# Opening expert blocks and tail of a two-layer vision tower: one-hots in parts, later table, uneven tail chunks, another reciprocal root

**Trace summary.** The page is one execution under the profiler, slowest core; times in us unless marked ns, Lnnn a source line. Parts: engine busy times, 40 slices in busy tenths (PEclk is TensorE's granted clock), DMA queues, the critical chain, the costliest instruction groups (busy, mean ns, idle before and its releaser), DMA issues.

```text
span 299.1 us, 5551 instructions
## 1 busy us (share of the span) xinstructions
PE 259.8 (87%) x1677; PEld 221.2 (74%) x1679; DVE 179.0 (60%) x474; ACT 128.5 (43%) x325; POOL 131.7 (44%) x146
## 2 busy tenths in 40 slices
PE   8939958673998999997878899999999999895985
PEld 8927636462987885465557799999999999883874
DVE  2598699248759535799798366844433334148930
ACT  4053845760355154253214534444455544403652
POOL 0471011799992000029218677665555555601200
PEclk9997968997799999998958699999999999997899
DMA  7920000000000000002466848889899894050000
GB/s 269 418 78 1 0 1 0 0 2 0 0 0 2 0 0 2 1 1 71 142 227 197 291 152 294 287 286 310 291 310 320 307 299 146 20 142 5 18 28 29
DMA packets 17503, 37.01 MB, mean 124 GB/s; under 512 B 2879, under 2 KB 9414, under 8 KB 17226
## 3 DMA queue, kind: packets, MB, share of 16 engines
q1 hardware_dynamic: 13706, 32.99, 32.6%
q0 software_dynamic: 2080, 2.15, 2.4%
q10 hardware_dynamic: 1696, 1.61, 1.6%
HBM read 34.06 MB, written 4.74 MB: 130 GB/s over the span
## 4 chain that ended last, share of the span: by engine, by line
PE 58%; DVE 22%; DMA 8%; ACT 6%; issue 4%; POOL 1%; ACTq 0%; DVEq 0%; POOLq 0%
PE PS L771 15%; PE PS L778 14%; PE PS L859 3%; PE PS L455 3%; PE PS L867 3%; DMA ssm<-in_ssm 3%; DMA R<-moe_rows,tabd 3%; DVE kern L1316 2%; PE PS L645 1%; PE PS L483 1%; PE PS L566 1%; PE PS L657 1%; PE PS L652 1%; DMA moe_out_rows<-R,ixs 1%; PE PS L659 1%
## 5 line engine op out<-in xcount | busy, mean ns | idle before, releaser
L1514 DVE TENSOR_TENSOR R<-PS,b1blk 128x512 f32<-128x512 f32 x48 | 33.2, 691 | 43.1 <-PE PS L771 43.1
L771 PE MATMUL PS<-R 128*128 x384 | 52.8, 282 | 1.8 <-DVE R L1508 1.3
L778 PE MATMUL PS<-R 128*128 128x128 f32 x384 | 50.9, 276 | 0.6 <-ACT R L1079 0.6
L1079 ACT ACTIVATE R<-R 128x512 f32<-128x512 f32 x48 | 30.2, 629 | 49.0 <-DVE R L1514 49.0
L771 PEld LDWEIGHTS PS<-R 128*128 128x128 f32 x384 | 48.4, 198 | 2.3 <-issue 2.2
L778 PEld LDWEIGHTS PS<-R 128*128 128x128 f32 x384 | 47.0, 193 | 0.8 <-ACT R L1079 0.8
L1743 POOL DMA_INDIRECT moe_out_rows<-R,ixs x32 | 31.4, 980 | 25.6 <-ACT R L1075 24.6
L1738 POOL DMA_INDIRECT R<-moe_rows,tabd x17 | 19.7, 1157 | 18.2 <-DVE tabd L1496 11.9
L455 PE MATMUL PS<-cst 128*128 128x256 f32 x94 | 25.9, 419 | 0.0
L455 PEld LDWEIGHTS PS<-cst 128*128 128x128 f32 x94 | 19.1, 211 | 3.0 <-issue 0.4
L1710 POOL TENSOR_TENSOR R<-R 128x1024 f32<-128x1024 f32 x8 | 20.6, 2615 | 0.1
(11 more groups left out here) (350 smaller groups left out, 537.9 us busy)
## 6 DMA issues: line engine op xcount, KB each, us to landing
R<-in_experts_w SPq DMA_DIRECT2D x48, 512.0 KB, 4.7
R<-in_L_ffn_W SPq DMA_DIRECT2D x2, 1024.0 KB, 11.4
R<-in_patches SPq DMA_DIRECT2D x2, 512.0 KB, 6.1
cst<-in_constants SPq DMA_DIRECT2D x1, 725.0 KB, 8.4
moe_rows<-R SPq DMA_DIRECT2D x1, 520.0 KB
residual_rows<-R SPq DMA_DIRECT2D x1, 520.0 KB
R<-in_tok_weights ACTq DMA_DIRECT2D x1, 512.0 KB, 4.1
RF<-in_L_ffn_Wf SPq DMA_DIRECT2D x2, 256.0 KB, 3.2
```

The lines of the kernel that those rows point to most:

```text
L771: last = mm(PS[:, j % RING, c * CAP:(c + 1) * CAP], ring[j][:, c * 128:(c + 1) * 128], xTs[:, bass.ds(begin, CAP)], start=True, stop=True)
L778: last = mm(PS[:, 4 + j % RING, 128:256], hs[:, j % RING, c * CAP:(c + 1) * CAP], ring[j][:, F1 + c * D:F1 + (c + 1) * D], start=c == 0, s ...
L1079: nc.scalar.activation(hs[:, j % RING, :], hpre[:, j % RING, :], ACT.Silu).then_inc(s["hss"], 1)
L1514: v.tensor_tensor(hpre[:, j % RING, :].rearrange("p (c q) -> p c q", c=4), PS[:, j % RING, :].rearrange("p (c q) -> p c q", c=4), bias, AL ...
```

**Timings so far.**

- median of three runs: 298.77 us (298.46 to 305.21)
- the profiled execution: 300.96 us, span 299.1 us
- mean granted clock of TensorE: 0.926
- busy: TensorE 259.8 us, VectorE 179.0, ScalarE 128.5, GpSimd 131.7
- building `ohP` / `ohQ` on VectorE: 2.56 / 1.80 us
- first hidden product of block 0 starts: 164.39 us
- hidden product of block 3 starts, then one block each 1.90 us: 174.26 us
- hidden product (`first`), output product (`second`) in rhythm, each: 0.89 us
- first scatter starts / last scatter starts: 182.06 / 260.78 us
- tail hidden products of chunks 0, 1, 2, 3: 3.78, 1.99, 2.00, 2.10 us
- tail output products of chunks 0, 1, 2, 3: 2.46, 1.95, 1.95, 2.95 us, the last end at 296.09

**Computes.**

```python
h = _ln(x, ln1_g, ln1_b).reshape(T, D)
...
vals, idx = jax.lax.top_k(probs, K)
w = vals / jnp.sum(vals, axis=-1, keepdims=True)
combine = jnp.zeros((T, E), x.dtype).at[jnp.arange(T)[:, None], idx].set(w)
eh = jax.nn.silu(jnp.einsum('td,edf->tef', h, W1) + b1)
eo = jnp.einsum('tef,efd->ted', eh, W2) + b2
moe = jnp.einsum('te,ted->td', combine, eo)
shared = (jax.nn.silu(h @ Ws1 + bs1) @ Ws2 + bs2) * SHARED_SCALE
hmoe = (moe + shared).reshape(B, S, D)
f = _ln(hmoe, ffln_g, ffln_b)
f = jax.nn.silu(f @ Wf1 + bf1) @ Wf2 + bf2
return x + hmoe + f
```

**Patch.** The padded one-hots are built in six parts of three columns, after the bias of blocks 1 to 6, and scaled in six parts after the evictions of blocks 2 to 7; the table's products and decode move from block 2 to block 8. Tokens are turned and taken two blocks ahead, after the block's products. The block numbers and offsets are evicted before the b1 products. The output product of the last block but one no longer waits for the last SiLU. The tail's chunks have 1, 2, 3 and 3 groups, the hidden products of a chunk go ahead of the output products of the one before, the last normalisation goes between two SiLUs, and the reciprocal root is a guess and a cubic polynomial in place of three Newton steps.

```diff
@@ -34,7 +34,7 @@
 NBLK = E1 + 2 * N // CAP
 U = 8
 PEEL = 2
-TABLE_AT = 2
+TABLE_AT = 8
 PARTS = 3
 RING = 4
 NCOL = (NBLK // U + 1) * U
@@ -46,9 +46,10 @@
 NP = NG * 128
 NJ = 2 * NG
 NCH = -(-2 * N // 128)
-TAIL = [(0, 2), (2, 4), (4, 6), (6, NG)]
-
-SQRT_GUESS = 1597463007.0 - 2.0 ** 22 - 2.0 ** 30
+TAIL = [(0, 1), (1, 3), (3, 6), (6, NG)]
+
+ROOT_SCALE, ROOT_GUESS = 0.72234384, 1595344896.0
+ROOT = (-3.7214643955, 5.6525492668, -4.5406141281, 2.4608776569)
 
 
 C_ID, C_CEN, C_ONE, C_PA, C_PB = 0, 128, 256, 384, 512
@@ -734,8 +735,8 @@
             behind(pad_b, tri_dn).then_inc(s["slt_ps"], 1)
 
             pe.wait_ge(s["obks"], 1)
-            mm(PS[0:1, 3, 400:400 + NCOL], vec(V_E, E1), obk[:, 1, :], start=True, stop=True)
-            mm(PS[0:1, 2, 400:400 + NCOL], vec(V_ONE, E1), obk[:, 2, :], start=True, stop=True)
+            mm(PS[0:1, 2, 300:300 + NCOL], vec(V_E, E1), obk[:, 1, :], start=True, stop=True)
+            mm(PS[0:1, 2, 400:400 + NCOL], vec(V_ONE, E1), obk[:, 2, :], start=True, stop=True).then_inc(s["blk_ps"], 1)
             for c in range(4):
                 last = mm(PS[:, 3, c * NCOL:(c + 1) * NCOL], b1all[:, c * 128:(c + 1) * 128], obk[:, 1, :], start=True, stop=True)
             last.then_inc(s["blk_ps"], 1)
@@ -785,24 +786,24 @@
             pe.wait_ge(s["slt_rd"], 2)
             pe.wait_ge(s["sh_sb"], 3)
             turn(0)
+            turn(1)
             for b in range(PEEL * U):
-                if b >= RING:
-                    pe.wait_ge(s["ysbs"], b + 1)
-                if b == TABLE_AT:
-                    pe.wait_ge(s["ohps"], 2)
-                    for j in range(NJ):
-                        r = rows(j % NG)
-                        last = mm(PS[:, 4 + b % RING, 256:256 + NCOL], ohP[0:r, j, :], ohQ[0:r, j, :], start=j == 0, stop=j == NJ - 1)
-                    last.then_inc(s["tabp_ps"], 1)
-                if b + 1 < NCH:
-                    turn(b + 1)
                 pe.wait_ge(s[f"w_in{b % U}"], 16 * (b // U + 1))
-                if b < NCH:
-                    pe.wait_ge(s["t_sb"], b + 1)
+                pe.wait_ge(s["t_sb"], b + 1)
                 first(b % U, slice(b, b + 1))
                 if b >= 2:
                     pe.wait_ge(s["hss"], b - 1 + RING)
                     second((b - 2) % U)
+                if b >= RING - 1:
+                    pe.wait_ge(s["ysbs"], b + 2)
+                if b == TABLE_AT:
+                    pe.wait_ge(s["ohps"], 7)
+                    for j in range(NJ):
+                        r = rows(j % NG)
+                        last = mm(PS[:, 4 + (b + 1) % RING, 256:256 + NCOL], ohP[0:r, j, :], ohQ[0:r, j, :], start=j == 0, stop=j == NJ - 1)
+                    last.then_inc(s["tabp_ps"], 1)
+                if b + 2 < NCH:
+                    turn(b + 2)
             pe.wait_ge(s["t_sb"], NCH)
             with pe.Fori(PEEL, pe_trips) as it:
                 for j in range(U):
@@ -811,9 +812,10 @@
                     pe.wait_ge(s["hss"], it * U + (j - 1 + RING))
                     pe.wait_ge(s["ysbs"], it * U + (j - 1))
                     second((j - 2) % U)
-            pe.wait_ge(s["hss"], pe_trips * U + RING)
+            pe.wait_ge(s["hss"], pe_trips * U + (RING - 1))
             pe.wait_ge(s["ysbs"], pe_trips * U)
             second(U - 2)
+            pe.wait_ge(s["hss"], pe_trips * U + RING)
             second(U - 1)
 
             pe.wait_ge(s["cmbs"], 1)
@@ -836,7 +838,7 @@
             pe.wait_ge(s["moe2_in"], 32)
             pe.wait_ge(s["ysbs"], pe_trips * U + RING)
 
-            keep_warm(7, 16)
+            keep_warm(7, 17)
 
             def turn_back(c):
 
@@ -849,8 +851,9 @@
                     last = tr(PS[:, c % 2, (g - lo) * 128:(g - lo) * 128 + r], xf[0:r, g, :], ident[0:r, 0:r])
                 last.then_inc(s["xf_ps"], 1)
 
-            turn_back(0)
-            for c, (lo, hi) in enumerate(TAIL):
+            def last_hidden(c):
+
+                lo, hi = TAIL[c]
                 cols_c = slice(128 * lo, min(N, 128 * hi))
                 pe.wait_ge(s["ffs"], c + 1)
                 for f in range(4):
@@ -858,6 +861,10 @@
                         pe.wait_ge(s["fss"], 4 * (c - 1) + f + 1)
                     mm(PS[:, 2 + f, 0:cols_c.stop - cols_c.start], wf1[:, f * 128:(f + 1) * 128], ff[:, cols_c], start=True, stop=True)\
                         .then_inc(s["f1_ps"], 1)
+
+            def last_outputs(c):
+
+                lo, hi = TAIL[c]
                 if c >= 2:
                     pe.wait_ge(s["fins"], c - 1)
                 for g in range(lo, hi):
@@ -867,8 +874,14 @@
                         last = mm(PS[0:rows(g), 6 + c % 2, (g - lo) * 128:(g - lo + 1) * 128], fs[:, f, gc(g)], wf2[:, f, :],
                                   start=f == 0, stop=f == 3)
                 last.then_inc(s["f2_ps"], 1)
-                if c + 1 < len(TAIL):
-                    turn_back(c + 1)
+
+            turn_back(0)
+            last_hidden(0)
+            for c in range(1, len(TAIL)):
+                turn_back(c)
+                last_hidden(c)
+                last_outputs(c - 1)
+            last_outputs(len(TAIL) - 1)
 
         @block.scalar
         def _(act):
@@ -1047,8 +1060,9 @@
             for k in range(3, SH_EARLY):
                 shared_silu(k)
             act.wait_ge(s["blk_ps"], 1)
-            nc.scalar.activation(bexp[:, :], PS[0:1, 3, 400:400 + NCOL], ACT.Copy).then_inc(s["blks"], 1)
+            nc.scalar.activation(bexp[:, :], PS[0:1, 2, 300:300 + NCOL], ACT.Copy).then_inc(s["blks"], 1)
             nc.scalar.activation(offs[:, :], PS[0:1, 2, 400:400 + NCOL], ACT.Copy).then_inc(s["blks"], 1)
+            act.wait_ge(s["blk_ps"], 2)
             nc.scalar.activation(b1blk[:, :, :].rearrange("p c i -> p (c i)"), PS[:, 3, 0:4 * NCOL], ACT.Copy)\
                 .then_inc(s["blks"], 1)
             for k in range(SH_EARLY, 2 * NC):
@@ -1061,10 +1075,13 @@
                 act.wait_ge(s["sh_ps"], g + 1)
                 nc.scalar.activation(base2[0:r, lo:hi, :], PS[0:r, g, 0:(hi - lo) * D].rearrange("p (b d) -> p b d", d=D),
                                      ACT.Copy).then_inc(s["sh_sb"], 1)
-            act.wait_ge(s["ohps"], 1)
-            for j in range(NJ):
-                last = nc.scalar.activation(ohQ[:, j, :], ohQ[:, j, :], ACT.Copy, scale=signed[:, j:j + 1])
-            last.then_inc(s["ohps"], 1)
+            def numbered(part):
+
+                act.wait_ge(s["ohps"], part + 1)
+                for j in range(part * NJ // 6, (part + 1) * NJ // 6):
+                    last = nc.scalar.activation(ohQ[:, j, :], ohQ[:, j, :], ACT.Copy, scale=signed[:, j:j + 1])
+                if part == 5:
+                    last.then_inc(s["ohps"], 1)
 
             act.wait_ge(s["blks"], 4)
             act_trips = act.value_load(trips[0:1, 0:1], min_val=PEEL + 1, max_val=NBLK // U)
@@ -1086,6 +1103,8 @@
                 if b >= 2:
                     act.wait_ge(s["y_ps"], b - 1 + U)
                     leave((b - 2) % U, ysb if b - 2 < U else ysb2)
+                if 2 <= b < 8:
+                    numbered(b - 2)
             with act.Fori(PEEL, act_trips) as it:
                 for j in range(U):
                     act.wait_ge(s["hps"], it * U + (j + 1))
@@ -1125,11 +1144,14 @@
 
             for c, (lo, hi) in enumerate(TAIL):
                 cols_c = slice(128 * lo, min(N, 128 * hi))
-                normalise(c)
+                if c < len(TAIL) - 1:
+                    normalise(c)
                 act.wait_ge(s["xf_ps"], c + 1)
                 nc.scalar.activation(ff[:, cols_c], PS[:, c % 2, 0:cols_c.stop - cols_c.start], ACT.Identity,
                                      scale=col(GF), bias=col(BF)).then_inc(s["ffs"], 1)
                 for f in range(4):
+                    if (c, f) == (len(TAIL) - 2, 2):
+                        normalise(c + 1)
                     act.wait_ge(s["f1_ps"], 4 * c + f + 1)
                     nc.scalar.activation(fs[:, f, cols_c], PS[:, 2 + f, 0:cols_c.stop - cols_c.start], ACT.Silu,
                                          bias=bf1[:, f:f + 1]).then_inc(s["fss"], 1)
@@ -1495,8 +1517,13 @@
             dve.wait_ge(s["tab_ps"], 1)
             v.tensor_scalar(tabd[:, :], PS[:, 6, 0:NCH], -1.0, 0.0, ALU.add, ALU.max).then_inc(s["tabs"], 1)
             places(2)
-            v.tensor_tensor(ohP, spread(iot16[:, :], 1, NJ), spread(slotb[:, 0, :], 2, CAP), ALU.is_equal)
-            v.tensor_tensor(ohQ, spread(iot16[:, 0:NCOL], 1, NJ), spread(slotb[:, 1, :], 2, NCOL), ALU.is_equal).then_inc(s["ohps"], 1)
+
+            def padded_part(k):
+
+                js = slice(k * NJ // 6, (k + 1) * NJ // 6)
+                v.tensor_tensor(ohP[:, js], spread(iot16[:, :], 1, NJ // 6), spread(slotb[:, 0, js], 2, CAP), ALU.is_equal)
+                v.tensor_tensor(ohQ[:, js], spread(iot16[:, 0:NCOL], 1, NJ // 6), spread(slotb[:, 1, js], 2, NCOL), ALU.is_equal)\
+                    .then_inc(s["ohps"], 1)
 
```

(32 more changed lines are left out.)

**After the run.** New time over old: 0.9893, so faster.

The kernel after takes 295.9 us (median, 295.3 to 296.79) against 299.16 us before (297.69 to 305.21); the ratio is 0.9893 with a 95% interval of 0.9857 to 0.993: 3.3 us, or 1.1%, faster. The profiled execution after took 295.3 us with a span of 293.4 us and a mean granted clock of 0.948. A ratio here is taken from the runs within 1.5% of the shortest run of their kernel and a median from all runs, so that the two can differ where a kernel's runs scatter.

A forecast was written before the change was run, and what follows sets the result against it. Two stretches were held to matter: the opening, where TensorE enters its 1.90 us block rhythm only at 174.26 us, and the tail. 298.8 - 3.0 (opening) - 0.5 (tail) = 295.3 us, 8 in 10 between 292.4 and 298.2 us.

The forecast's parts named there:

- the one-hots' removal: Opening: with the one-hots out of the front, rows land about 2 us earlier and block 0's SiLU follows its bias.
- The gather beside the one-hots: Opening: the gather that lasted 3.14 us beside the one-hots should be issued in 1 us.
- The clock of the opening: Opening: granted clock 0.50 between 167.2 and 173.0 us; if it still falls, only about 1 us is left; 3 us taken.
- 4.1 us net with the clock up: Opening: 5.6 us won by block 3, less the table's 0.9 us and about 0.6 us for VectorE's work per block.
- block 3 at 168.6 us: Opening: four hidden products, one output product and short turns from 164.39 us put block 3 there instead of 174.26 us: 5.6 us.
- the table and VectorE's added work: Within the blocks: given back are 0.9 us for the table and about 0.6 us for VectorE's work per block.
- The tail, 0.5 us: Tail: gives 0.5 us, with a 2 us wait of the second chunk on VectorE and TensorE's work unchanged.
- the cheaper root and the small first chunk: Tail: three operations of 0.195 us less per chunk and a one-group first chunk bring the first transpose about 2 us ahead.
- the half clock may go: Tail: with the first transpose earlier, the half-clocked stretch from 272.7 to 280.4 us may go.
- a slower kernel: Clock falls in both stretches, early blocks 2.1 us, second tail chunk costs 3 us against 1 won: 301 us; over 2% slower 0.04.
- The early output product: Tail: the earlier output product of the last block but one saves 0.26 us, as scatters are 1.28 us apart anyway.

The follow-up runs named there:

- even chunks: The changed kernel with the tail's chunks of 2, 2, 2, 3 groups again; 300.13 us beside 300.19 us for the kernel before, ratio 0.9948 (0.9898 to 0.9997).

**Why the prediction was right.**

The time was forecast as 295.3 us and came out as 295.9 us. The forecast's main terms had the right sign and nearly the right sum, 3.5 us against 3.3 us, but the opening's was mis-sized, the tail's size isn't settled by the runs, and one mechanism did not act as described.

**Main cause: the opening.** One-hots in parts among the blocks, the later table and tokens turned two blocks ahead let TensorE enter its rhythm sooner. With these parts of the change alone the kernel took 296.12 us beside 299.87 us (ratio 0.9849, 0.9775 to 0.9923), about the gain of the whole change. The run times alone don't rank the opening before the tail, since the tail alone has a ratio of 0.9903 (0.9846 to 0.996); the medians (3.75 us against 1.05 us) and the traces do. In the traces the stretch from the first expert block to the tenth fell from 21.09 to 17.89 us, and it was 17.86 to 17.90 us in all four profiles with the new opening. A second profile with the old opening has 19.41 us.

**It needs both of its parts.** The forecast summed the one-hots' removal and the look-ahead without asking whether one works without the other. With the look-ahead alone the kernel took 301.16 us beside 299.87 us (ratio 1.0028): the third gather still took 3.14 us to issue, and ScalarE numbered the one-hots for 4.75 us. With the parts alone and tokens one block ahead it took 298.52 us beside 300.19 us (ratio 1.0, 0.9943 to 1.0058): TensorE waited for the rows of the next block with ready work behind them. The one profile of that run is kinder to it than its times: counted from the gather table, the tenth block came 27.99 us later, against 30.74 us before and 27.33 us after, with the products ahead of block 0 at full clock.

**The gather beside the one-hots.** The forecast said that the third gather would be issued in 1 us; it took 1.00 us instead of 3.14. Before, it had started at 158.70 us and ended at 161.84, 0.87 us after the first one-hot operation had ended; the fourth took 1.41 us and ended 0.87 us after the second one-hot operation. The Trainium skill, page "SBUF — State Buffer", section "SBUF: two separate sides", says that VectorE and GpSimd share a port pair that one of them holds for a whole instruction, VectorE among other cases with two inputs in SBUF while GpSimd reads SBUF, and that a DMA issued by GpSimd can't write its descriptors while it is locked out. The one-hot operations have two inputs in SBUF, and the trace agrees as far as the ends go: delayed until after an operation of 2.56 us, not delayed without one. That the third gather then finished while the second one-hot operation was running (160.89 to 162.69 us) stays unexplained here.

**The clock of the opening was weighed as a risk; in the traces it was the smaller share.** The forecast put 4.1 us on a clock that stays up and 1 us on one that falls, and took 3. The clock stayed at 1.00 in all four profiles of the new opening, where before it was 0.50 between 167.2 and 173.0 us. The kernel before with twelve filler products there kept 1.00 as well; it reached the tenth block 1.30 us sooner after the gather table, and the whole opening 2.11 us sooner still, both at full clock. So a little over a third of the gain in this pair of traces was the clock, and 2.1 us were waits. The clock's share is not settled beyond that pair. The old opening also differed by itself: with only the tail changed and no filler, the tenth block came 29.09 us after the gather table, sooner than with the fillers (29.44 us). And by its run times the kernel with fillers took 297.06 us beside 299.28 us (ratio 0.9888, 0.9812 to 0.9963), as large a gain as that of the whole change. The Trainium skill, page "TensorE: Matmul & The Clock Gate", section "What's actually happening", says that the throttled state is the default and that activity releases it; the run with fillers agrees.

**The step that was over-sized: 4.1 us net with the clock up.** Measured were 3.41 us from the gather table to the tenth block, less 0.52 us given back by the last block, 2.9 us. The forecast had block 3 at 168.6 us, 4.2 us after block 0, and so 5.6 us won. Its own terms don't give that: four hidden products and one output product of 0.9 us are 4.5 us without the turns, while in the timeline only three hidden products and one output product lie ahead of block 3. Block 3 came 5.09 us after block 0 instead of 9.71 us, 4.62 us won, since TensorE was idle for 0.83 or 0.84 us ahead of block 2 in all four profiles with the new opening. The profile puts that down to VectorE's `take`, but the take of block 2's tokens ran from 164.96 to 165.36 us, behind the bias of block 0, and was over when the idle time began at 165.42 us; the hidden product started 0.90 us after it. In the code only the load of the block's offset into a register stands between that take and the product; that it is the cause was not isolated. From block 3 to the tenth block the kernel after took 12.80 us instead of 11.38 us, so the table and VectorE's added work cost 1.42 us, as the forecast had it (1.5 us).

The 0.52 us were given back mostly at block 11, which came 2.37 us after block 10 instead of 1.90: the table's decode had put off the bias of block 9 to 182.90 us, and with it the SiLU and the eviction at 184.16 us, for which the next transpose waits. That transpose still came in rhythm, at 184.73 us; the hidden product of block 11 behind it came late, at 185.31 us, 0.89 us after the eviction had ended. Over all profiles the stretch from the gather table to the last block is 96.6 to 96.8 us with the new opening, and 99.60 and 97.95 us in the two profiles with the old one as it stood, which makes 2.1 us on the mean. That the forecast's 3 us came out near is in part luck: it was a middle between 4.1 us with the clock up and 1 us with the clock down, the clock stayed up, and the discount for its fall stood in for the idle time ahead of block 2 and the late decode.

**The tail, 0.5 us: its size is open, and its reasons were mostly others.** The forecast let the cheaper root and the small first chunk move the first transpose ahead by 2 us, and it moved by 1.7 us, counted from the first combine. But it said that the half clock may go. It moved: TensorE waited 2.08 us between the first two chunks, and the second chunk's hidden products took 3.56 us instead of 2.0. With fillers in that gap they took 1.99 us, and the tail from first combine to last finish 27.22 instead of 28.68 us. The forecast did name this fall of the clock, though only on its way to a slower kernel. It also missed that VectorE's finish of chunk 0, which stands ahead of the last combine, must now wait for outputs that come after the next chunk's hidden products: 2.11 us of waiting. With the fillers that wait was 0.44 us, so most of it went with the half clock; with even chunks it was 2.78 us although the hidden products of the first three chunks ran at full clock, so there VectorE waited for the new order without it. The old order with uneven chunks was not run. The half clock and this wait ate what the root saved (0.59 us per chunk), and the stage stayed at 28.7 us in this pair; it was 27.58 to 28.74 us in the five profiles with the old tail, and 28.68 and 29.48 us in the two with the new one. The half clock of the first chunk was also gone with even chunks (hidden products of 1.99 us), so the small first chunk isn't needed for that; the change puts two more filler products ahead of the first transpose, and their share was not measured.

What the tail did win lies ahead of that stage and was not in the sum: the first combine came 5.16 us after the last scatter instead of 6.60 us. Of that, the first combine starts 2.19 us instead of 2.98 us after the start of the read, for a first chunk of one group instead of two. The other 0.65 us, from the last scatter to the start of the read, lies within what executions differ by (2.82 to 3.20 us in the four profiles with the new tail, 3.10 to 4.19 us in the five with the old one) and has no cause shown here. The early output product gave 0.25 us, as forecast (0.26). With the tail changed alone the kernel took 298.82 us beside 299.87 us, by the ratio 1.2 to 4.6 us less. From the last block to the end the tail won 0.7 us on the mean of the profiles (44.27 us in five with the old tail, 43.53 us in the two that have the new tail as it stands), but the five lie between 43.13 and 45.19 us and the two at 42.97 and 44.09 us. So the tail's size stays open, and the forecast's 0.5 us is neither confirmed nor refuted.

**What to carry to other kernels.**

Moving preparation work off the front pays only if the data that the front needs also come ahead of the work: here each half alone won nothing that could be measured, and both together 1.5%. When a chain is made shorter at one place, follow the in-order engine behind it, as its next instruction may wait for work that the change made later. Where a profile names an operation as what ended a wait, compare the end of that operation with the start of the wait. And an idle stretch that a change removes in one chunk can come back in the next one, with the half clock behind it.

**What the runs showed of the hardware that was not expected.**

TensorE's clock differs from execution to execution on untouched code: the 36 shared-expert products ahead of block 0 took 4.38 us in one profile and 6.01 to 6.82 us in the eight others. A transpose that TensorE had to wait for was followed by its next hidden product only 0.86 and 1.01 us later (163.86 to 164.72 us with the look-ahead alone, 166.93 to 167.94 us with the parts alone), where the two are 0.11 us apart in the rhythm. The 0.90 us from the end of a take to the hidden product of block 2, in the kernel after, is of the same size, and so are the 0.89 us from the end of the eviction that a transpose waits for to the hidden product of block 11 behind it. In each case there stands in between the load of the block's offset into a register; that this load is the cause wasn't isolated.
